# Expert gating with ScalarE's silu and one GpSimd product, and hid's lower part on GpSimd

### What does this kernel compute?

```python
def _L0_ffn_ref(hidden_states, Wr, br, Wgu, bgu, Wd, bd):
    ALPHA, LIMIT, TOP_K = 1.702, 7.0, 2
    logits = jnp.einsum('bsh,he->bse', hidden_states, Wr) + br
    topk_vals, topk_idx = jax.lax.top_k(logits, TOP_K)
    router_scores = jax.nn.softmax(topk_vals, axis=-1)
    gu = jnp.einsum('bsh,ehf->bsef', hidden_states, Wgu) + bgu
    gu = jnp.minimum(gu, LIMIT)
    gate = gu[..., :I]
    up = jnp.maximum(gu[..., I:], -LIMIT)
    glu = gate * jax.nn.sigmoid(gate * ALPHA)
    activated = (up + 1.0) * glu
    down = jnp.einsum('bsei,eih->bseh', activated, Wd) + bd
    sel = jnp.take_along_axis(down, topk_idx[..., None], axis=2)
    return jnp.sum(sel * router_scores[..., None], axis=2)
...
h = _L0_tok_ref(x, ...)
h = _layernorm(h + _L0_attn_ref(h, ...))
h = _layernorm(h + _L0_ffn_ref(h, ...))
```

### Which lines change?

ScalarE applies Silu with a scale of 1.702 to the gate, which is 1.702 times gate * sigmoid(1.702 gate); the copy of the spread shares carries the factor 1/1.702. So one GpSimd product, silu times spread, gives glu, for all 24 units. The subtraction hid - hid_hi of the first 22 units moves from VectorE to GpSimd, in one loop with the products; the last two stay on VectorE. The gate's buffer is free after silu, not after glu. The router's two shares are 0.5 +- 0.5 tanh(gap/2), one Tanh and two Copies in place of two Sigmoids.

```diff
@@ -244,7 +245,7 @@
                 return min(UNITS, v + 1 - lag + sum(v >= c for c in sooner)) if v >= first else 0
             return range(upto(u - 1), upto(u))
 
-        GLU_ON_DVE = 2
+        LO_ON_DVE = 2
         LAST_STEP = UNITS + DOWN[0] - len(DOWN[2])
         FIRST_PART_DOWN = next(u for u in range(LAST_STEP) if FT - 1 in due(u, DOWN))
 
@@ -407,22 +408,31 @@
             for k in range(PAIRS, PIECES):
                 split_lo(k)
 
-            for u, (part, t) in enumerate(units):
-                n = part_range(part)[1]
+            def weighted(u):
+                n = part_range(units[u][0])[1]
                 r = u % RING
-                pool.wait_ge(sig_done, u + 1)
+                pool.wait_ge(silu_done, u + 1)
                 pool.wait_ge(spread_done, u + 1)
                 if u >= RING:
-                    pool.wait_ge(glu_done, u - RING + 1)
-                pool.tensor_tensor(sig_w[:, r, 0:n], sig[:, r, 0:n], spread[:, r, 0:n], ALU.mult)\
-                    .then_inc(sigw_done, 1)
-                if u >= UNITS - GLU_ON_DVE:
-                    continue
-                pool.wait_ge(sigw_done, u + 1)
+                    pool.wait_ge(hid_done, u - RING + 1)
+                pool.tensor_tensor(glu[:, r, 0:n], silu[:, r, 0:n], spread[:, r, 0:n], ALU.mult)\
+                    .then_inc(glu_done, 1)
+
+            def hidden_lo(u):
+                n = part_range(units[u][0])[1]
+                r = u % RING
+                pool.wait_ge(hid_hi_done, u + 1)
                 if u >= RING:
-                    pool.wait_ge(hid_done, u - RING + 1)
-                pool.tensor_tensor(glu[:, r, 0:n], sig_w[:, r, 0:n], gate[:, u % GU_RING, 0:n], ALU.mult)\
-                    .then_inc(glu_done, 1)
+                    pool.wait_ge(down_ps, tiles_down(u - RING))
+                pool.tensor_tensor(hid_lo[:, r, 0:n], hid[:, r, 0:n], hid_hi[:, r, 0:n].bitcast(F32),
+                                   ALU.subtract).then_inc(hid_lo_done, 1)
+
+            for u in range(LAST_STEP):
+                for v in due(u, SPREAD):
+                    weighted(v)
+                for v in due(u, LO):
+                    if v < UNITS - LO_ON_DVE:
+                        hidden_lo(v)
 
 
         @block.scalar
@@ -447,8 +457,11 @@
 
                 a, b = PARTS[part]
                 act.wait_ge(router, 6 * part + 5)
-                for k, sign in ((0, 1.0), (1, -1.0)):
-                    act.activation(share[:, k, a:b], gap[:, a:b], ACT.Sigmoid, scale=sign).then_inc(share_done, 1)
+                act.activation(half_gap[:, a:b], gap[:, a:b], ACT.Tanh, scale=0.5).then_inc(half_gap_done, 1)
+                act.wait_ge(half_gap_done, part + 1)
+                for k, sign in ((0, 0.5), (1, -0.5)):
+                    act.activation(share[:, k, a:b], half_gap[:, a:b], ACT.Copy, bias=0.5, scale=sign)\
+                        .then_inc(share_done, 1)
 
             def route_rounded(part):
                 a, b = PARTS[part]
@@ -554,9 +567,9 @@
                     n = part_range(part)[1]
                     act.wait_ge(gate_done, u + 1)
                     if u >= RING:
-                        act.wait_ge(sigw_done, u - RING + 1)
-                    act.activation(sig[:, u % RING, 0:n], gate[:, u % GU_RING, 0:n], ACT.Sigmoid, scale=ALPHA)\
-                        .then_inc(sig_done, 1)
+                        act.wait_ge(glu_done, u - RING + 1)
+                    act.activation(silu[:, u % RING, 0:n], gate[:, u % GU_RING, 0:n], ACT.Silu, scale=ALPHA)\
+                        .then_inc(silu_done, 1)
                 if u == 1:
                     route_rounded(0)
                 if u == 12:
@@ -565,8 +578,9 @@
                     n = part_range(units[v][0])[1]
                     act.wait_ge(spread_ps, v + 1)
                     if v >= RING:
-                        act.wait_ge(sigw_done, v - RING + 1)
-                    act.activation(spread[:, v % RING, 0:n], bank[spread_bank(v)][:, 0:n], ACT.Copy)\
+                        act.wait_ge(glu_done, v - RING + 1)
+                    act.activation(spread[:, v % RING, 0:n], bank[spread_bank(v)][:, 0:n], ACT.Copy,
+                                   scale=1.0 / ALPHA)\
                         .then_inc(spread_done, 1)
                 for v in due(u, HIDDEN):
                     if v == UNITS - 2:
@@ -822,7 +836,7 @@
                 r = u % GU_RING
                 dve.wait_ge(gate_ps, u + 1)
                 if u >= GU_RING:
-                    dve.wait_ge(glu_done, u - GU_RING + 1)
+                    dve.wait_ge(silu_done, u - GU_RING + 1)
                 dve.tensor_scalar(gate[:, r, 0:n], bank[GATE_BANK[u % 2]][:, 0:n],
                                   sm[:, COL["bg"][0] + t:COL["bg"][0] + t + 1], LIMIT, ALU.add, ALU.min)\
                     .then_inc(gate_done, 1)
@@ -836,11 +850,6 @@
 
                 n = part_range(units[u][0])[1]
                 r = u % RING
-                if u >= UNITS - GLU_ON_DVE:
-                    dve.wait_ge(sigw_done, u + 1)
-                    dve.wait_ge(hid_done, u - RING + 1)
-                    dve.tensor_tensor(glu[:, r, 0:n], sig_w[:, r, 0:n], gate[:, u % GU_RING, 0:n], ALU.mult)\
-                        .then_inc(glu_done, 1)
                 dve.wait_ge(glu_done, u + 1)
                 dve.wait_ge(up_done, u + 1)
                 if u >= RING:
@@ -856,7 +865,7 @@
                 if u >= RING:
                     dve.wait_ge(down_ps, tiles_down(u - RING))
                 dve.tensor_tensor(hid_lo[:, r, 0:n], hid[:, r, 0:n], hid_hi[:, r, 0:n].bitcast(F32),
-                                  ALU.subtract).then_inc(hid_lo_done, 1)
+                                  ALU.subtract).then_inc(hid_lo_last, 1)
 
             def sum_h1(i):
 
@@ -923,7 +932,8 @@
                 for v in due(u, HIDDEN):
                     hidden(v)
                 for v in due(u, LO):
-                    hidden_lo(v)
+                    if v >= UNITS - LO_ON_DVE:
+                        hidden_lo(v)
                 if u in (8, 9):
                     choose(1, [(1, 3)[u - 8]])
                 if u == 10:
@@ -1158,7 +1168,10 @@
             def down(u):
                 part, t = units[u]
                 a, b = PARTS[part]
-                pe.wait_ge(hid_lo_done, u + 1)
+                if u < UNITS - LO_ON_DVE:
+                    pe.wait_ge(hid_lo_done, u + 1)
+                else:
+                    pe.wait_ge(hid_lo_last, u - (UNITS - LO_ON_DVE) + 1)
                 for i in range(a, b):
                     rows = LAST if i == TILES - 1 else P
                     cols = slice((i - a) * P, (i - a) * P + rows)
```

More of the change, by code:

```diff
@@ L117, in build_program @@
         gap = sb(ctx, "gap", [P, TILES])
+        half_gap = sb(ctx, "half_gap", [P, TILES])
         share = sb(ctx, "share", [P, 2, TILES])
@@ L171, in build_program @@
             up = sb(att, "up", [P, GU_RING, NMAX])
-        sig = sb(ctx, "sig", [P, RING, NMAX])
+        silu = sb(ctx, "silu", [P, RING, NMAX])
         spread = sb(ctx, "spread", [P, RING, NMAX])
-        sig_w = sb(ctx, "sig_w", [P, RING, NMAX])
         glu = sb(ctx, "glu", [P, RING, NMAX])
@@ L217, in build_program @@
         spread_ps, gate_ps, up_ps = sem("spread_ps"), sem("gate_ps"), sem("up_ps")
-        spread_done, gate_done, up_done, sig_done = (
-            sem(n) for n in ("spread_done", "gate_done", "up_done", "sig_done"))
-        sigw_done, glu_done, hid_done = sem("sigw_done"), sem("glu_done"), sem("hid_done")
+        spread_done, gate_done, up_done, silu_done = (
+            sem(n) for n in ("spread_done", "gate_done", "up_done", "silu_done"))
+        glu_done, hid_done, hid_lo_last = sem("glu_done"), sem("hid_done"), sem("hid_lo_last")
+        half_gap_done = sem("half_gap_done")
         hid_hi_done, hid_lo_done, down_ps = sem("hid_hi_done"), sem("hid_lo_done"), sem("down_ps")
```

### Where does the old version spend its time?

The page is one execution under the profiler, slowest core; times in us unless marked ns, Lnnn a source line. Parts: engine busy times, 40 slices in busy tenths (PEclk is TensorE's granted clock), DMA queues, the critical chain, the costliest instruction groups (busy, mean ns, idle before and its releaser), DMA issues.

```text
span 138.2 us, 2796 instructions
## 1 busy us (share of the span) xinstructions
PE 116.9 (85%) x955; PEld 108.4 (78%) x955; DVE 114.7 (83%) x273; ACT 67.8 (49%) x156; POOL 94.7 (69%) x104
## 2 busy tenths in 40 slices
PE   6886999700899999999989999779999998999750
PEld 2474899600898999989969899679999997999650
DVE  5695499999589675977988979998999899887972
ACT  4381268004065673789657455435636436336701
POOL 8499999992029986885905797984677987774200
PEclk9999999995599999999999999999999999999998
DMA  4999600007001535230000000000000000000012
GB/s 117 363 409 331 274 0 7 0 0 195 14 0 38 175 104 124 94 104 0 5 0 0 0 7 0 0 0 0 5 0 0 0 2 7 0 0 0 0 57 75
DMA packets 4159, 8.66 MB, mean 63 GB/s; under 512 B 442, under 2 KB 1418, under 8 KB 4146
## 3 DMA queue, kind: packets, MB, share of 16 engines
q1 hardware_dynamic: 4146, 8.50, 19.1%
HBM read 8.04 MB, written 0.45 MB: 62 GB/s over the span
## 4 chain that ended last, share of the span: by engine, by line
PE 48%; DVE 30%; issue 7%; POOL 7%; DMA 3%; ACT 1%; DVEq 1%; SPq 1%; POOLq 0%
PE bank L1132 16%; PE bank L1175 10%; PE bank L1032 5%; DVE keys L664 4%; DVE hid_lo L858 4%; DVE hid L849 3%; DMA we_raw<-w_emb 3%; PE bank L1048 3%; PE bank L1073 3%; POOL we_sb L346 2%; DVE causal_bf L649 2%; PE bank L1059 2%; POOL we_sb L348 2%; POOL we_sb L343 2%; PE bank L1027 2%
## 5 line engine op out<-in xcount | busy, mean ns | idle before, releaser
L417 POOL TENSOR_TENSOR sig_w<-sig,spread 128x256 f32<-128x256 f32 (+1 forms) x24 | 22.9, 953 | 16.0 <-DVE hid L849 6.6
L388 POOL TENSOR_TENSOR experts_lo<-stage,experts_hi 128x704 fp32r<-128x704 f32 x12 | 20.3, 1702 | 1.7 <-ACT experts_hi L481 1.5
L558 ACT ACTIVATE sig<-gate 128x256 f32<-128x256 f32 (+1 forms) x24 | 10.8, 451 | 21.5 <-DVE gate L826 21.5
L424 POOL TENSOR_TENSOR glu<-sig_w,gate 128x256 f32<-128x256 f32 (+1 forms) x22 | 19.7, 896 | 1.7
L1175 PE MATMUL bank<-experts_hi,hid_hi 128*128 128x192 f32 (+1 forms) x60 | 16.6, 277 | 2.7 <-DVE hid_lo L858 2.7
L858 DVE TENSOR_TENSOR hid_lo<-hid,hid_hi 128x256 fp32r<-128x256 f32 (+1 forms) x24 | 17.4, 733 | 0.1
L1175 PE MATMUL bank<-experts_hi,hid_lo 128*128 128x192 f32 (+1 forms) x60 | 16.2, 270 | 0.0
L1175 PE MATMUL bank<-experts_lo,hid_hi 128*128 128x192 f32 (+1 forms) x60 | 16.2, 270 | 0.0
L400 POOL TENSOR_TENSOR probs<-expd,prob_inv 74x444 f32<-74x444 f32 x8 | 7.4, 931 | 11.5 <-DVE prob_inv L705 8.5
L1132 PE MATMUL bank<-h_ahi,experts_hi 128*128 128x256 f32 (+1 forms) x48 | 15.0, 313 | 0.0
L826 DVE TENSOR_SCALAR gate<-bank,sm 128x256 f32<-128x256 f32 (+1 forms) x24 | 12.4, 518 | 3.0 <-PE bank L1132 2.9
(11 more groups left out here) (163 smaller groups left out, 364.8 us busy)
## 6 DMA issues: line engine op xcount, KB each, us to landing
stage<-w_experts SPq DMA_DIRECT2D x12, 352.0 KB, 3.1
x_raw<-x_t SPq DMA_DIRECT2D x6, 296.0 KB, 4.7
we_raw<-w_emb SPq DMA_DIRECT2D x1, 480.0 KB, 4.0
wqk_raw<-w_qk SPq DMA_DIRECT2D x1, 384.0 KB, 5.8
out<-result SPq DMA_DIRECT2D x2, 192.0 KB, 2.0
sm<-small SPq DMA_DIRECT2D x1, 271.5 KB, 6.0
sel_raw<-sel SPq DMA_DIRECT2D x1, 240.0 KB
wv_raw<-w_v SPq DMA_DIRECT2D x1, 192.0 KB, 6.2
```

The source lines that it names most:

```text
L388: pool.tensor_tensor(experts_lo[:, lot, cols], stage[:, k % STAGES, :], experts_hi[:, lot, cols].bitcast(F32), ALU.subtract).then_inc(spli ...
L417: pool.tensor_tensor(sig_w[:, r, 0:n], sig[:, r, 0:n], spread[:, r, 0:n], ALU.mult)\
L424: pool.tensor_tensor(glu[:, r, 0:n], sig_w[:, r, 0:n], gate[:, u % GU_RING, 0:n], ALU.mult)\
L558: act.activation(sig[:, u % RING, 0:n], gate[:, u % GU_RING, 0:n], ACT.Sigmoid, scale=ALPHA)\
```

### How long did it take before?

| | before |
|---|---|
| time, median of 3 runs | 140.05 us (139.89 to 140.09) |
| profiled execution, its time and span | 139.95 us, 138.2 us |
| TensorE matmuls busy | 116.9 us, 85% of the span |
| VectorE busy | 114.7 us, 83% |
| GpSimd busy | 94.7 us, 69% |
| ScalarE busy | 67.8 us, 49% |
| TensorE's share of the chain that ended last | 48% |
| VectorE's share of that chain | 30% |

### Did it help?

New time over old: 1.0121, so slower.

The changed kernel took 141.71 us (median of 4 runs, 141.54 to 141.88), against 140.04 us before. The ratio is 1.0121, with a 95% interval of 1.0103 to 1.0139, so it is slower by about 1.7 us. The profiled execution took 141.88 us, with a span of 140.1 us.

The account below looks back on a forecast made before the run. TensorE was taken to set the pace for most of the expert stage's second part, VectorE to lead in the first. Gains of 0.8 + 0.7 - 0.3 = 1.2 us gave 138.8 us from 140.04, range 137.3 to 140.6.

Parts of the forecast that it names:

- 0.3 us for new waits: Expert stage: a deduction of 0.3 us from the expected gain, for new waits that the change would bring.
- 0.8 us won at TensorE's waits: TensorE's waits for hid_lo after 80 us: 0.8 us gained of up to 2.7, GpSimd giving back a good part.
- 0.7 us won at the end: Very end: VectorE loses two products of 0.496 us, about 0.7 us of their 1.0 us being on the path.
- the strongest way to a slower kernel: Last eight units: subtraction behind newest product, TensorE waits some 0.3 us a unit, 2.4 in all; ends about 140.9 us.
- the likeliest case: Whole kernel: a gain of 1.2 us, to 138.8 us; chance of faster by over 0.2% 0.67.
- The ceiling that I took for the waits: TensorE's waits for the lower part of hid after 80 us: at most their 2.7 us of idle time to gain.
- its relief: VectorE, expert stage: loses 22 subtractions, about 0.8 us each in the second part, and two end products of 0.496 us.
- what I took it to: GpSimd: one subtraction costs the same as the product it replaces, 0.998 us, so load stays near 2.05 us a unit.
- nearly as full in the first part: First part of the expert stage: GpSimd nearly as full as VectorE was, which was busy 5.97 us from 84 to 90.

### Why was the prediction wrong?

The change was forecast to take 138.8 us, within 137.3 to 140.6, and faster with a chance of 0.67. It took 141.71 us, 1.2% more than before.

**The main cause** is the order of two instructions in GpSimd's queue. In each step the changed kernel issues the product of the newest unit (silu times spread) and only then the subtraction hid - hid_hi of an older unit, whose result hid_lo TensorE waits for. With these two exchanged and nothing else (below: the good order) the kernel took 136.46 us, 2.9% less than before. As written it took 141.44 us in a second set of runs, and 0.8 to 1.2% more than the kernel before in the two sets. The order is worth about 5 us, some three times the loss of 1.7 us.

**The step that failed: 0.3 us for new waits.** The forecast was a sum: 0.8 us won at TensorE's waits, 0.7 us won at the end, 0.3 us lost to new waits. The mechanism of the loss had been named as the strongest way to a slower kernel, but for the last eight units alone and at 2.4 us, and the likeliest case held only 0.3 us of it. Even that slower case was to end at 140.9 us, outside the range that was given. I had seen that an older unit's subtraction would stand behind the newest one's product; I did not follow it through the steps where the schedule catches up. The largest idle times of TensorE in the changed kernel are not at the end: 1.14 us at the very first down step, 1.04 and 0.75 us where two products stand ahead of one subtraction, and 0.62 us near the end. These and one of 0.21 us sum to 3.76 us.

The rest of the 5 us is in these waits and in three shorter ones, but idle time does not show it, because the records of matmuls overlap. At the first down step TensorE's starts lie 1.40 us apart in the changed kernel (79.89 and 81.29) and 0.11 us in the good order (80.06 and 80.17): some 1.3 us lost, where the idle time reads 1.14. Both kernels run the same 454 recorded matmuls in the same order from the transposes of the routes to the last down matmul. Compared one by one, from start to start, the changed kernel needs 5.25 us more. Eight matmuls at which it waits for GpSimd's subtraction, three of them with an idle time under 0.1 us, account for 5.15 us and the ones right behind them for 0.62 us; the rest is 0.52 us shorter.

**What the order costs has two parts.** With the subtraction first, but held until the newest unit's silu and spread were there, the kernel took 138.44 us. So 2.0 us come from waiting for data that the subtraction does not use, and 3.0 us go with the product's own 0.74 to 0.97 us of work ahead of it.

**The gains were undersized.** I summed 0.8 us at the waits and 0.7 us at two products of VectorE's at the end, 1.5 us; no run takes the two apart. With silu and the single product, but every subtraction on VectorE, the kernel took 138.11 us, a gain of 2.3 us. With the subtractions on GpSimd in the good order the gain is 4.0 us. The ceiling that I took for the waits, TensorE's 2.7 us of idle time at the down matmuls, was too low for the reason just given: from start to start, six waits for VectorE's hid_lo cost the kernel before 3.6 us against the good order. From the start of the transposes of the routes to the start of the last down matmul TensorE took 61.9 us before (71.17 to 133.05), 63.3 us in the changed kernel (71.68 to 134.99) and 58.1 us in the good order (71.86 to 129.93).

**What held.** VectorE got its relief (5.78 to 4.08 us busy in the stretch from 102 to 108 us), and GpSimd's subtraction costs what I took it to: 0.937 us, against 0.998 us for the product that it replaced. I had expected GpSimd to be nearly as full in the first part as VectorE had been, which was busy for 5.97 of 6 us from 84 to 90 us; it was busy for 4.32 us there. It was not too full: the same load in the other order left TensorE no wait for it.

**What it was not.** The change brings a second table load of 1.28 us ahead of the first silu, because each of the first tanh and the first silu brings a load of its own. With one load in place of two (a silu of one column ahead of the tanh) the first spread matmul came 0.17 us earlier after the transposes, and the kernel took 141.40 us, the same. The length of a load agrees with the Trainium skill, page ScalarE: Activation LUTs, section What ACT_TABLE_LOAD costs, which gives about 1283 ns for a load; each load here is recorded with 1.28 us. Nothing more is seen beside it: the first silu starts 0.01 us after its load has ended. Of the second load's 1.28 us at most the 0.17 us reached TensorE, which had gate and up to work on meanwhile. Nor was it the moment at which TensorE's clock rises around 40 us, which differs from run to run: in the good order, the fastest of all, the transposes started at 71.86 us, later than in the changed kernel (71.68 us).

### What carries over to other kernels?

When an operation moves to another engine, ask at once what stands ahead of it in that engine's queue at each step, and give the place in front to the operation whose consumer waits now, not to the one that starts the newest unit. Where a schedule catches up (two new items in one step), go through that step by hand. Idle time of 0.0 at an operation does not show that it is on time: look at the idle time of what stands ahead of it in the queue, and at when its inputs were there. And where matmul records overlap, measure a wait of TensorE from start to start; its idle time is too short by a part of each wait.

### What did the runs show of the hardware?

The same subtraction takes VectorE one of two very different times. In the kernel before, 12 of them at 336 columns had a mean of 798 ns, but none took that: five took 1.21 to 1.22 us and seven 0.49 to 0.51 us. All five long ones began while GpSimd was in an operation. Of the seven short ones four began up to 0.18 us ahead of one of GpSimd's, and three after GpSimd's last had ended at 128.96 us. One of each kind, from the timelines of VectorE and GpSimd:

```profile
122.83 1.21 DVE L858 TENSOR_TENSOR hid_lo<-hid,hid_hi 128x336 fp32r<-128x336 f32 x1
125.47 0.50 DVE L858 TENSOR_TENSOR hid_lo<-hid,hid_hi 128x336 fp32r<-128x336 f32 x1
129.25 0.50 DVE L858 TENSOR_TENSOR hid_lo<-hid,hid_hi 128x336 fp32r<-128x336 f32 x1
...
122.72 0.95 POOL L417 TENSOR_TENSOR sig_w<-sig,spread 128x336 f32<-128x336 f32 x1 [0.72 <-ACT sig L558]
125.51 1.23 POOL L417 TENSOR_TENSOR sig_w<-sig,spread 128x336 f32<-128x336 f32 x1 [0.70 <-ACT spread L569]
```

In the changed kernel the two that VectorE kept, after GpSimd's last operation had ended, had a mean of 502 ns. With all of them on VectorE the mean was 796 ns again. The Trainium skill, page SBUF — State Buffer, section Who interferes with whom, says that a VectorE instruction with two SBUF inputs contends with a GpSimd instruction that reads SBUF. The rows at 336 columns fit that; at 256 columns they are less clean (at 80.58 us one that began while GpSimd was in a product took 0.41 us), and no run was made to prove it. Slow operations of this kind have not simply gone with the subtraction: VectorE's hid, which also reads two tiles in SBUF, had a mean of 639 ns at 336 columns in the changed kernel and 547 ns before.

TensorE's granted clock is at 0.50 (1.2 GHz) when its work resumes at 35 us, after 8.3 us without any, and returns to 1.00 (2.4 GHz) at another time in each run. The code of all these kernels is the same up to there. A window of the changed kernel (the clock is the third number from the end):

```profile
39.00:40.00 1.00, 1.00 (x8) 1.00 (x7) 1.00 (x3) 0.58 (x1) 0.00 (x0) 0.50 0.00 0
```

The same window of the kernel with all subtractions on VectorE:

```profile
39.00:40.00 1.00, 1.00 (x12) 0.95 (x11) 1.00 (x3) 0.30 (x1) 0.00 (x0) 1.00 0.00 0
```

The transposes of the routes, with which the experts' stage begins, started between 71.08 and 71.86 us in the profiles; the kernel before and the changed one differed by 0.51 us there, before the change acts on the experts. Differences of that size between single profiles are no evidence for a change behind them.
